# Down products of the first two expert tiles in full float from whole operands

## What was changed

For hidden tiles 0 and 1, the operands of the down product are no longer split. ScalarE writes the gelu straight from PSUM to a float32 tile (`gelu_whole`), and the blended down weights to another (`mixed_whole`); their `high` and `low` steps go. TensorE makes each product as one float32 matmul from these (`down_whole`). The ups of these tiles, and all of tiles 2 to 7, stay as they were. The counts that others wait for are adapted, and some waits now name the high-part or gelu counter in place of the low-part counter.

```diff
+WHOLE = 2
...
-    def __init__(self, core, room, banks, two_banks, turns):
+    def __init__(self, core, room, banks, two_banks, turns, whole):
         self.banks, self.two_banks, self.turns = banks, two_banks, turns
+        self.whole, self.split_again = len(whole), whole[-1] + 1
+        over = Room(core.nc, room.at)
         self.parts = [room.parts(f"gelu{n}", [P, BLK]) for n in range(RING)]
+        self.wholes = [over.parts(f"gelu_whole{n}", [P, BLK], F32)[0] for n in range(RING)]
...
     def up(self, pe, n, w, h):
 
-        if n >= self.turns:
-            pe.wait_ge(self.lo_done, max(self.turns, n - 1))
+        if n >= self.split_again + 2:
+            pe.wait_ge(self.lo_done, n - 1 - self.whole)
+        elif n >= self.turns + 2:
+            pe.wait_ge(self.gelu_done, n - 1)
+        elif n >= self.turns:
+            pe.wait_ge(self.lo_done, self.turns)
...
+    def gelu_whole(self, act, n, bias):
+
+        act.wait_ge(self.up_mm, n + 1)
+        act.wait_ge(self.used, n - RING + 1)
+        act.activation(self.wholes[n % RING][:, :], self.bank(n)[:, :], ACT.Gelu_apprx_tanh,
+                       bias=bias).then_inc(self.gelu_done, 1)
+
+    def splits(self, n):
+
+        return n + 1 if n < self.turns else n + 1 - self.whole
...
     def down_tokens(self, pe, n, f, w, banks, tiles=range(TT), begun=False):
 
-        pe.wait_ge(self.lo_done, n + 1)
+        pe.wait_ge(self.lo_done, self.splits(n))
...
+    def down_whole(self, pe, n, w, banks):
+
+        pe.wait_ge(self.gelu_done, n + 1)
+        for i in range(TT):
+            mm = pe.matmul(banks[i // 2][:, (i % 2) * D:(i % 2 + 1) * D],
+                           self.wholes[n % RING][:, i * P:(i + 1) * P], w, start=False, stop=False,
+                           skip_group_check=True)
+        mm.then_inc(self.used, 1)
...
+    over = Room(core.nc, ring_room.at)
+    mixed_whole = [over.parts(f"mixed_whole{n}", [P, CHUNK], F32)[0] for n in range(WHOLE)]
...
                 dve.wait_ge(shared_done, adds_before(m + 1))
-                dve.wait_ge(mlo_done, m - 1)
+                if m >= 2 + WHOLE and m < 2 + 2 * WHOLE:
+                    dve.wait_ge(mhi_done, m - 1)
+                else:
+                    dve.wait_ge(mlo_done, m - 1 if m < 2 + WHOLE else m - 1 - WHOLE)
...
-        act.activation(mixed[f % MIX_RING][0][:, cols], pMix[m % 2][:, cols], ACT.Identity).then_inc(mhi_done, 1)
+        to = mixed_whole[f] if 2 <= m < 2 + WHOLE else mixed[f % MIX_RING][0]
+        act.activation(to[:, cols], pMix[m % 2][:, cols],
+                       ACT.Identity).then_inc(mhi_done, 1)
...
     def ffn_up(pe, f, b):
-        pe.wait_ge(mlo_done, f + 1 if f < 2 else mix_of(f) + 1)
+        pe.wait_ge(mlo_done, f + 1)
...
     def ffn_down(pe, f, b, tiles=range(TT)):
-        pe.wait_ge(mlo_done, mix_of(f) + 1)
+        if f < WHOLE:
+            pe.wait_ge(mhi_done, mix_of(f) + 1)
+            return hid.down_whole(pe, ffn_step(f, b), mixed_whole[f][:, DH * P:CHUNK], pOut[b])
+        pe.wait_ge(mlo_done, f + 1)
...
-        hid.gelu(act, ffn_step(f, b), mb1[:, f:f + 1])
+        (hid.gelu_whole if f < WHOLE else hid.gelu)(act, ffn_step(f, b), mb1[:, f:f + 1])
...
         ffn_gelu(act, 0, 0)
-        hid.high(act, ffn_step(0, 0))
         mixed_high(act, 2)
         scale(act, 4, 0)
         ffn_gelu(act, 0, 1)
-        hid.high(act, ffn_step(0, 1))
         for e in (1, 2):
             scale(act, 4, e)
         ffn_gelu(act, 1, 0)
-        hid.high(act, ffn_step(1, 0))
         mixed_high(act, 3)
         ffn_gelu(act, 1, 1)
-        hid.high(act, ffn_step(1, 1))
         for e in range(SHARED):
             scale(act, 5, e)
...
-        hid.low(dve, ffn_step(0, 0))
         for k in range(links_of(3)):
             link(dve, 3, k)
-            if k == 0:
-                mixed_low(dve, 2)
-            if k == 2:
-                hid.low(dve, ffn_step(0, 1))
         for f in range(2, FT):
 
             for k in range(links_of(mix_of(f))):
                 link(dve, mix_of(f), k)
-                if k == 0:
+                if k == 0 and f > 2:
                     mixed_low(dve, mix_of(f) - 1)
-                    if f == 2:
-                        hid.low(dve, ffn_step(1, 0))
                     if f > 3:
                         hid.low(dve, ffn_step(f - 2, 1))
-            hid.low(dve, ffn_step(1, 1) if f == 2 else ffn_step(f - 1, 0))
+            if f > 2:
+                hid.low(dve, ffn_step(f - 1, 0))
```

More of the change, by code:

```diff
@@ L113, in split, with parts @@
         return (self.sb(name + "_hi", shape, F32R), lo), whole
-    def parts(self, name, shape):
-        return self.sb(name + "_hi", shape, F32R), self.sb(name + "_lo", shape, F32R)
+    def parts(self, name, shape, dt=F32R):
+        return self.sb(name + "_hi", shape, dt), self.sb(name + "_lo", shape, dt)
 class TokenNorm:
@@ L1377, in low @@
         hi, lo = self.parts[n % RING]
-        dve.wait_ge(self.hi_done, n + 1)
+        dve.wait_ge(self.hi_done, self.splits(n))
         dve.tensor_tensor(lo[:, :], self.bank(n)[:, :], hi[:, :].bitcast(F32), ALU.subtract).then_inc(self.lo_done, 1)
     def down(self, pe, n, f, w, banks):
-        pe.wait_ge(self.lo_done, n + 1)
+        pe.wait_ge(self.lo_done, self.splits(n))
         for m in range(DH):
@@ L1432, in levels_and_experts @@
     gB = small.sb("gB", [P, EXPERTS])
-    hid = Hidden(core, gelu_room, bank[2:4] + bank[6:8], bank[2:4], LEVELS * NBLK * FT)
+    hid = Hidden(core, gelu_room, bank[2:4] + bank[6:8], bank[2:4], LEVELS * NBLK * FT,
+                 range(LEVELS * NBLK * FT, LEVELS * NBLK * FT + WHOLE * NBLK))
     pMix = bank[6:8]
```

## The program it belongs to

```python
def _L1_ffn_ref(hidden_states, gate_w1, gate_b1, gate_w2, gate_b2, W1, b1, W2, b2, TW1, Tb1, TW2, Tb2):
    B, S, H, F, E = (8, 512, 256, 1024, 8)
    x = hidden_states                                     # here (8, 1024, 256)
    h = jax.nn.relu(jnp.einsum('bsh,oh->bso', x, gate_w1) + gate_b1)
    g = jnp.einsum('bso,eo->bse', h, gate_w2) + gate_b2
    g = g.mean(axis=1)
    mW1 = W1 + jnp.einsum('be,efh->bfh', g, TW1)
    mb1 = b1 + g @ Tb1
    mW2 = W2 + jnp.einsum('be,ehf->bhf', g, TW2)
    mb2 = b2 + g @ Tb2
    u = jax.nn.gelu(jnp.einsum('bsh,bfh->bsf', x, mW1) + mb1[:, None, :])
    return jnp.einsum('bsf,bhf->bsh', u, mW2) + mb2[:, None, :]
...
    x = x + _layernorm(_L1_ffn_ref(_layernorm(x, axis=-1), ...), axis=-1)
```

## Where the time went without the edit

| | |
|---|---|
| time, median of 3 runs | 451.71 us (442.19 to 466.61) |
| profiled execution, its own time | 442.55 us |
| its span, slowest core (others) | 440.8 us (437.1 to 439.4) |
| granted TensorE clock, cores | 0.964 to 0.973 |
| PE busy | 387.8 us (88%) |
| DVE busy | 281.9 us (64%) |
| ACT busy | 223.9 us (51%) |
| POOL busy | 105.2 us (24%) |
| chain that ended last | PE 74%, DVE 7%, ACT 6%, issue 6%, POOL 3%, DMA 2% |

### Profiler output for the unedited kernel

One profiled execution on the slowest core, in us unless ns is written; L12 is line 12 of the kernel. 1 busy time (PEld: TensorE's weight loads), 2 busy tenths in 40 slices (PEclk: granted clock), 3 DMA queues, 4 the chain that ended last, 5 costly groups with the idle time before them and its releaser, 6 DMA issues.

```text
span 440.8 us, 5808 instructions; the slowest of 8 cores (437.1 to 440.8 us)
## 1 busy us (share of the span) xinstructions
PE 387.8 (88%) x2154; PEld 293.9 (67%) x2154; DVE 281.9 (64%) x603; ACT 223.9 (51%) x396; POOL 105.2 (24%) x111
## 2 busy tenths in 40 slices
PE   1599899999779959995879999999999998987992
PEld 0243444689447847773758887888898987676992
DVE  3469979978766646886442464632234865779956
ACT  1575925211633745403415766764644546668753
POOL 1500038705242470000230000000000130576603
PEclk9999989999999989998869999999999999999998
DMA  7900043001300000000378006000570048191002
GB/s 182 262 2 2 1 95 90 0 1 64 129 0 0 2 0 1 1 1 2 109 243 274 1 1 202 13 0 0 189 243 0 1 134 296 48 331 52 0 1 95
DMA packets 10683, 33.85 MB, mean 77 GB/s; under 512 B 3856, under 2 KB 7194, under 8 KB 8608
## 3 DMA queue, kind: packets, MB, share of 16 engines
q1 hardware_dynamic: 9924, 33.28, 23.9%
q10 hardware_dynamic: 732, 0.22, 0.2%
HBM read 32.44 MB, written 1.05 MB: 76 GB/s over the span
## 4 chain that ended last, share of the span: by engine, by line
PE 74%; DVE 7%; ACT 6%; issue 6%; POOL 3%; DMA 2%; ACTq 0%; POOLq 0%; DVEq 0%
PE bank L85 15%; PE bank L86 14%; PE bank L87 14%; PE bank L384 5%; PE bank L407 3%; PE bank L964 3%; DMA dec<-decay_dram 2%; PE bank L431 2%; PE bank L1272 2%; PE bank L957 2%; PE bank L229 2%; PE bank L445 2%; PE bank L469 2%; PE bank L1311 1%; PE bank L207 1%
## 5 line engine op out<-in xcount | busy, mean ns | idle before, releaser
L1379 DVE TENSOR_TENSOR gelu_lo<-bank,gelu_hi 128x512 fp32r<-128x512 f32 x64 | 43.6, 688 | 66.7 <-ACT gelu_hi L1374 66.6
L1368 ACT ACTIVATE bank<-bank,lv_b 128x512 f32<-128x512 f32 x48 | 31.6, 658 | 63.5 <-PE bank L87 63.0
L85 PE MATMUL bank<-hp_hi,lv_w_lo 128*128 128x512 f32 x96 | 38.9, 406 | 1.4 <-DVE hp_lo L1559 1.4
L1374 ACT ACTIVATE gelu_hi<-bank 128x512 fp32r<-128x512 f32 x64 | 38.3, 599 | 2.0
L87 PE MATMUL bank<-hp_hi,lv_w_hi 128*128 128x512 f32 x96 | 38.8, 404 | 0.0
L86 PE MATMUL bank<-hp_lo,lv_w_hi 128*128 128x512 f32 x96 | 38.8, 404 | 0.0
L157 POOL TENSOR_TENSOR lv_back_scale<-lv_back_ve,mhalf 128x2 f32<-128x2 f32 (+1 forms) x3 | 3.0, 987 | 125.5 <-DVE lv_back_ve L152 125.5
L85 PE MATMUL bank<-gelu_hi,lv_w_lo 128*128 128x512 f32 x64 | 26.1, 408 | 3.9 <-DVE gelu_lo L1379 3.9
L1805 DVE SCALAR_TENSOR_TENSOR bank<-tw,gB,bank 128x512 f32<-128x512 f32 (+1 forms) x39 | 25.4, 652 | 1.1
L86 PE MATMUL bank<-gelu_lo,lv_w_hi 128*128 128x512 f32 x64 | 25.9, 405 | 0.0
L87 PE MATMUL bank<-gelu_hi,lv_w_hi 128*128 128x512 f32 x64 | 25.7, 402 | 0.0
(11 more groups left out here) (287 smaller groups left out, 1023.0 us busy)
## 6 DMA issues: line engine op xcount, KB each, us to landing
tw<-experts_dram SPq DMA_DIRECT2D x8, 2304.0 KB, 11.8
lv_w_whole<-cms_w_dram SPq DMA_DIRECT2D x6, 1024.0 KB, 9.1
x<-u_dram SPq DMA_DIRECT2D x2, 512.0 KB, 7.6
grid<-grid_dram SPq DMA_DIRECT2D x1, 1024.0 KB, 9.5
back_grid<-back_grid_dram SPq DMA_DIRECT2D x1, 1024.0 KB, 10.7
out_dram<-z SPq DMA_DIRECT2D x4, 256.0 KB, 2.3
wi<-in_w_dram SPq DMA_DIRECT2D x1, 512.0 KB, 7.9
wi<-in_w_dram SPq DMA_DIRECT2D x1, 256.0 KB, 5.5
```

Of the source, the lines that this page charges most:

```text
L85: pe.matmul(out, w_lo, x_hi, start=start, stop=False, **kw)
L1368: act.activation(self.bank(n)[:, :], self.bank(n)[:, :], ACT.Gelu_apprx_tanh, bias=bias).then_inc(self.gelu_done, 1)
L1374: act.activation(self.parts[n % RING][0][:, :], self.bank(n)[:, :], ACT.Identity).then_inc(self.hi_done, 1)
L1379: dve.tensor_tensor(lo[:, :], self.bank(n)[:, :], hi[:, :].bitcast(F32), ALU.subtract).then_inc(self.lo_done, 1)
```

## A guess before measuring

TensorE paces the last stage, the experts' feed-forward; only the start of tile 3's ups could move the end. Carrying 0.85 us through gave 442.55 - 0.85 = 441.7 us, range 440.5 to 452.0, within 2% at 0.97.

## On the chip

Slower: a run takes 1.3% more time than it did.

The kernel after took 462.63 us in the median of 5 runs (448.27 to 495.01), the kernel before 443.78 us in the median of its 5 (441.19 to 466.61). The ratio is 1.0128, 95% interval 1.0070 to 1.0185: slower by 1.3%. It is taken over fast executions only (447.07, which is one more than the five, 448.27 and 448.74 us after, 441.19, 442.19 and 443.78 us before), leaving out those in which one die spanned over 1% more than the other at a lower clock or the time was over 1.5% above the fastest. The profiled execution took 448.27 us, with a span of 446.4 us.

The account below looks back on a forecast made before the run.

Parts of the forecast that it names:

- The upper end of the range: Whole kernel time: at most 452.0 us, set long above because runs of the kernel before reach from 442.19 to 466.61.
- The float32 products: TensorE downs of tiles 0 and 1: 0.434 us per product, 1.74 us per down, four 6.9 us instead of 5.8.
- The slower rival: TensorE downs: 0.55 us a product, weights not hidden; four take 8.8 us, ending 396.2; time 443.4 us; no separate chance.
- the mixed low part comes 0.85 us earlier: Chain to ups of tile 2: scaling about 0.75 us earlier, share, link and low part too; 394.5 instead of 395.39.
- The rest follows unchanged: TensorE from the ups of tile 3, starting near 400.1: later work runs without a gap, so 0.85 us carries through.

## Afterwards

### Why the prediction was wrong

**The main cause of the measured 1.3% is the granted clock, and nothing shows that it is the change's doing.** In the profiled execution of the changed kernel two pairs of cores ran at a clock of 0.81 from about 368 us to the end and spanned 445 to 446 us, while the other cores spanned 437.6 to 440.2 us. The time is that of the slowest core, and in each of the five timed executions at least two cores had a mean clock of 0.939 or less, against 0.953 and more on a core that kept its clock. The median of 462.63 us is an execution in which all four cores of one die were at 0.901 to 0.914 and spanned 454.8 to 460.8 us. The 0.81 set in twelve microseconds before the first changed instruction. The kernel before, run again unchanged on one chip, did the same from 366 to 370 us on, in 32 of 76 core pairs; the changed kernel, run again on that chip, in 9 of 24. There the medians were 447.5 us for the changed kernel and 450.85 us for the one before: the order had turned round. That the first measurement met the lowered clock more with one kernel than with the other is thus put down to chance. It fits what was measured, but was not settled on the chip of the first measurement: the clocks of the five runs of before there are not on record, only those of the profiled one, which had no such core.

The Trainium skill ("TensorE: Matmul & The Clock Gate", section "Seeing it yourself") tells of a peak-current limit that takes a whole die to 13/16 of the clock once three of its cores run dense matmuls. The level agrees with 0.81; the reach does not, since here cores 0 and 1 had it while cores 2 and 3 of their die spanned 440.2 and 437.7 us at 0.963 and 0.965. Nothing here shows what trips it.

**The upper end of the range failed for the time.** The prediction set 452.0 us as its upper end because runs of before had reached 466.61 us, which lies above it, and took an undisturbed 442.55 us as the base of its sum. The measured median was 462.63 us. A base taken from one execution says nothing of how often a core pair is lowered: when the kernel before was run again, 18 of 19 runs had such a pair on one chip and 10 of 23 on another.

**The float32 products were priced right for a core at full clock.** The forecast was 0.434 us a product and 6.9 us for sixteen. The sixteen took 7.07 us, to the end of the last record. The slower rival, 0.55 us a product because the weights are not hidden, did not come on these cores, and no run shows that price. On a core at 0.81 the sixteen took 8.57 us, which is the clock and which the prediction did not carry. At full clock the products did not set the pace: with them replaced by single passes (2.07 us), the ups of tile 2 started just as late, 8.2 to 8.3 us after the first down.

**The step "the mixed low part comes 0.85 us earlier" failed.** The chain was the right one: gelu, scaled, share, link, mixed low part. ScalarE's scaling did start 0.69 us earlier against the first down. The prediction had put this at about 0.75 us, more than the 0.50 us between the two starts that it read, and then carried 0.85 us through without saying why. What it left out altogether is that two engines of the chain can hold each other up. The share came early as well, and with it GpSimd was free to begin the next one, at 389.14 us, 0.14 us before VectorE's link at 389.28. That link reads two tiles of SBUF, the weights and the share, and took 1.70 us instead of 0.76. It ended at 390.98, 0.57 us after GpSimd's 1.27 us instruction had. In the kernel before, at full clock, VectorE came first (390.06 against 390.52) and the link took 0.76 us. So the ups of tile 2 came 0.2 us later than before, not 0.85 us earlier. With GpSimd's next share held until the link was done, and nothing else changed, the link took 0.76 us and the ups started 7.28 us after the first down, against 8.0 before and 8.2 after the change: a gain of 0.7 us, so 0.85 was also too much. This is what the Trainium skill states ("SBUF — State Buffer", section "Who interferes with whom"): a VectorE instruction with two inputs in SBUF and a GpSimd instruction that reads SBUF take turns, and whichever starts first holds the other up for its whole length. By that rule, the trace agrees, with 1.70 us against 0.76.

On cores at lowered clock the collision is in both kernels. There the kernel before also had GpSimd first, by 0.12 to 0.15 us, and a link of 1.69 to 1.70 us on all six such cores of its second profiled execution. So there the change does bring the start of the ups forward, from 8.9 us after the first down to 8.2.

**"The rest follows unchanged" held only in part.** From the ups of tile 3 to the last product it is 31.1 us on a core that stays at full clock. Where the clock falls to 0.50 behind the 2.6 us wait ahead of those ups, it is 32.3 to 33.9 us. That costs more than all that the change was forecast to give. It came on two of eight cores in the profiled execution of the kernel before, on one of four cores at full clock in that of the kernel after and on three of six when that ran again, and on all eight with the share held back. What decides it is not shown. The mean span with the share held back was 0.6 us below the kernel before (437.85 +-0.16 against 438.44 +-0.14), which the errors do not tell from the 0.7 us won at the start of tile 2.

**The verdict of the change itself.** On cores at full clock, on the same chip, it is 437.9 us against 437.8, each +-0.2: nothing that can be measured. On cores at lowered clock it is 445.8 us against 448.5, 2.7 us better. There the kernel before dropped further, to 0.54 at 396 to 398 us and 0.51 at 403 to 406, behind its two waits; on the four cores at lowered clock in the changed kernel's first profiled execution, and on the two in its second, the distances show neither fall (6.1 us from the ups of tile 2 to those of tile 3 instead of 7.35, and 35.0 us from there to the last product instead of 36.3). Changing the products alone, with all waits as before, shortened TensorE's idle ahead of the ups of tile 2 from 2.3 to 0.3 us on such cores, took away the first fall (6.03 us) but not the second (36.3), and gave 447.2 us. So 1.3 of the 2.7 us come from TensorE being kept at work by the longer products. The rest goes with the ups of tile 2 starting 0.7 us earlier and with the missing second fall, whose cause stays open.

### What to carry to other kernels

When a producer on GpSimd is made faster, look at what it starts next: two engines that had missed each other by half a microsecond can collide, and a row whose one instruction takes twice its usual length is where it shows. Work taken off TensorE ahead of a wait need not be a gain: single passes in place of float32 products here cost 3.3 us by the clock. And before a difference of one per cent on eight cores is explained, compare the spans and clocks of single cores, and run the old kernel against itself.

### What the hardware showed beyond what was expected

- A third level of the granted clock, 0.81, beside 1.00 and 0.50. In the profiled executions it set in between 366 and 370 us, on pairs of cores, and lasted to the last product; by their mean clocks 32 of 76 pairs of the kernel before had it on one chip and 15 of 92 on another. It made a core 8 to 11 us longer.
- The two lowerings go together: on cores at 0.81 the clock still went to about 0.50 behind waits (0.54 and 0.51 in the kernel before), and back to 0.81. It also went there with no idle ahead: core 0 of the kernel after was at 0.50 from about 385 to 388 us, though TensorE had been busy without a gap since 374 us.
- In an idle of 6.21 us on TensorE the clock fell, and it was 0.50 over 391 to 395 us. With 4.62 us filled by products of the identity the clock stayed at 1.00 on that core, and the mean span of cores at full clock went from 441.3 to 438.3 us.
- A share of 1.27 us on GpSimd, begun 0.14 us before it, stretched a link on VectorE from 0.76 to 1.70 us. Which of the two came first changed with the clock alone: in the unchanged kernel the link took 0.76 us on the ten profiled cores at full clock and 1.69 to 1.70 us on the six at 0.81.
